# Embedding tables and a small MLP: nine fields looked up by one-hot matmuls instead of eight, with another start, another last group and another end

**Trace summary.** The page is one execution under the profiler, slowest core; times in us unless marked ns, Lnnn a source line. Parts: engine busy times, 40 slices in busy tenths (PEclk is TensorE's granted clock), DMA queues, the critical chain, the costliest instruction groups (busy, mean ns, idle before and its releaser), DMA issues.

```text
span 380.3 us, 5607 instructions
## 1 busy us (share of the span) xinstructions
PE 341.6 (90%) x1970; PEld 295.9 (78%) x1970; DVE 225.2 (59%) x582; ACT 237.4 (62%) x212; POOL 282.4 (74%) x299
## 2 busy tenths in 40 slices
PE   0559999999999999999999999999999999966574
PEld 0547887888788888888888878887888788956564
DVE  8345567466767657665767477657765766450222
ACT  1077686888667676888676757787877677720000
POOL 7777777777777777777777777777777777777770
PEclk9999999999999999999999999999999999995555
DMA  9899989635973398329923885269323333233331
GB/s 173 178 340 149 313 242 310 201 28 74 314 194 30 24 287 267 28 24 290 264 30 28 215 238 131 26 84 331 58 26 26 25 28 26 29 27 23 28 26 8
DMA packets 52549, 48.90 MB, mean 129 GB/s; under 512 B 17666, under 2 KB 46890, under 8 KB 51498
## 3 DMA queue, kind: packets, MB, share of 16 engines
q1 hardware_dynamic: 39040, 38.90, 33.4%
q0 software_dynamic: 9216, 9.46, 25.4%
q10 hardware_dynamic: 4266, 0.19, 1.0%
HBM read 48.38 MB, written 0.14 MB: 128 GB/s over the span
## 4 chain that ended last, share of the span: by engine, by line
PE 68%; POOL 14%; DVE 6%; issue 5%; DMA 5%; ACT 1%; POOLq 0%; DVEq 0%; ACTq 0%; SPq 0%
PE looked_ps L601 44%; PE projected_ps L589 18%; POOL emb L310 14%; PE hidden_ps L613 5%; DMA row_bc<-digits_dram 2%; DVE tableT L449 2%; DMA digits_dram<-digitsT 1%; DMA emb<-in_L_rec_tables,row_index 1%; DVE key L435 1%; DMA sparse_sb<-in_r_sparse_x 1%; DVE picked L482 1%; DVE embT L498 1%; ACT onehot L342 1%; PE last_ps L613 1%; DVE own L458 0%
## 5 line engine op out<-in xcount | busy, mean ns | idle before, releaser
L310 POOL DMA_INDIRECT emb<-in_L_rec_tables,row_index x288 | 279.6, 971 | 88.3 <-issue 87.1
L342 ACT ACTIVATE onehot<-key,bias 128x2048 fp32r<-128x2048 f16 x104 | 208.5, 2006 | 50.0 <-PE looked_ps L601 44.3
L601 PE MATMUL looked_ps<-onehot,parts 128*128 128x512 f32 x832 | 222.0, 408 | 11.8 <-ACT onehot L342 8.6
L601 PEld LDWEIGHTS looked_ps<-onehot,parts 128*128 128x128 f32 x832 | 148.2, 190 | 45.0 <-ACT onehot L342 8.8
L589 PEld LDWEIGHTS projected_ps<-w_bd,tableT 128*128 128x128 f32 x800 | 105.1, 195 | 16.6 <-DMA w_bd<-in_L_rec_tw 9.5
L589 PE MATMUL projected_ps<-w_bd,tableT 128*128 128x64 f32 x800 | 104.6, 275 | 9.5 <-DMA w_bd<-in_L_rec_tw 9.5
L458 DVE COPY own<-projected_ps 128x128 f32<-128x128 f32 (+1 forms) x104 | 29.7, 285 | 83.5 <-PE projected_ps L589 83.4
L449 DVE STREAM_TRANSPOSE tableT<-table 128x512 f32<-128x512 f32 (+1 forms) x104 | 70.7, 681 | 0.0
L350 ACT ACTIVATE parts<-diff 128x128 fp32r<-128x128 f32 (+1 forms) x104 | 31.5, 303 | 47.5 <-DVE diff L464 35.4
L471 DVE TENSOR_TENSOR parts<-diff,parts 128x128 fp32r<-128x128 f32 (+1 forms) x104 | 28.8, 277 | 27.1 <-ACT parts L350 27.1
L498 DVE STREAM_TRANSPOSE embT<-emb 128x512 f32<-128x512 f32 x36 | 25.3, 704 | 25.3 <-DMA emb<-in_L_rec_tables,row_index 25.3
(11 more groups left out here) (65 smaller groups left out, 30.6 us busy)
## 6 DMA issues: line engine op xcount, KB each, us to landing
table<-in_L_rec_tables SPq DMA_DIRECT2D x7, 3072.0 KB
row_bc<-digits_dram SPq DMA_DIRECT2D x8, 1024.0 KB
emb<-in_L_rec_tables,row_index POOLq DMA_INDIRECT x288, 3.5
h_bc<-digits_dram SPq DMA_DIRECT2D x8, 512.0 KB, 5.0
table<-in_L_rec_tables SPq DMA_DIRECT2D x1, 2048.0 KB
table<-in_L_rec_tables SPq DMA_DIRECT2D x1, 1024.0 KB, 6.9
table<-in_L_rec_tables SPq DMA_DIRECT2D x8, 53.0 KB
w_bd<-in_L_rec_tw SPq DMA_DIRECT2D x4, 72.0 KB, 9.0
```

Source lines behind the costliest of these rows:

```text
L310: pool.indirect_dma_start(out=emb[:, tg % BUFFERS, f, t4 * D:(t4 + 1) * D], out_offset=None, in_=rows_v, in_offset=bass.IndirectOffsetOnAx ...
L342: act.activation(onehot[:, j % SLOTS, :], key[:, s % 2, :], ACT.Sigmoid, bias=bias[:, g:g + 1], scale=STEEP).then_inc(onehot_ready, 1)
L601: last = pe.matmul(looked_ps[q][:, :], parts[:, j % SLOTS, part, :], onehot[:, j % SLOTS, q * BANK:(q + 1) * BANK], start=g == 0 and part ...
```

**Starting point.**

| What | Value |
|---|---|
| time, median of 3 | 381.31 us (381.3 to 382.01) |
| profiled execution: time, span | 382.1 us, 380.3 us |
| busy PE, ACT, DVE, POOL | 341.6, 237.4, 225.2, 282.4 us |
| chain that ended last, whole span | PE 68%, POOL 14%, DVE 6%, issue 5%, DMA 5% |
| lookup matmuls (L601), projection matmuls (L589) | 832 and 800 records |
| gathers (POOL, L310) | 288, mean 971 ns busy |
| one pick, one sum of a bank (DVE, 128x512) | mean 733 ns, 682 ns |
| granted clock of PE from 25 to 340 us, 340 to 350 us, 350 to 381 us | 1.00, 0.70, 0.50 of full speed |

**Computes.**

```python
def _L0_rec_ref(dense_x, sparse_x, tables, w1, b1, w2, b2, tw1, tb1, tw2, tb2):
    B, F, D, DENSE, CARD = (2048, 26, 64, 13, 12500)
    H_BOT, H_TOP = (8, 16)
    dense_out = jnp.maximum(dense_x @ w1 + b1, 0.0) @ w2 + b2
    emb = jax.vmap(lambda t, idx: t[idx], in_axes=(0, 1), out_axes=1)(tables, sparse_x)
    interaction = jnp.concatenate([emb.reshape(emb.shape[0], -1), dense_out], axis=1)
    logits = jnp.maximum(interaction @ tw1 + tb1, 0.0) @ tw2 + tb2
    return jax.nn.sigmoid(logits)
```

**Modification.**

- Nine fields are looked up and 17 gathered: 117 steps instead of 104, 272 gathers instead of 288. All field counts follow from `LOOKED_UP`.
- The 13th group of a table has 212 rows. Before, these were 53 partitions of four rows: four projection records and eight lookups of 128 rows of columns. Now the rows are laid out as 32 rows by 8; the transposes repeat them four times, and the four quarters hold the high and the low part for each of two halves of the partitions. A lookup of this step is one matmul of 64 rows in each bank, and its columns come from an equality on DVE (`last_columns`) instead of from the key. The banks are taken in the order 0, 2, 1, 3.
- The keys of the first field do not go through memory: DVE spreads its digits over a diagonal (`spread`), PE sums them into all partitions with a matrix of ones (`spread_digits`), ACT copies the group out, and DVE makes the key from PSUM. The digits of the other fields are computed and stored behind this (`other_digits`). The first field's weights and the first two groups of its table are loaded by transfers of their own; the loads of the dense part move from ACT's queue to SP's, and its step from 1 to 14. The first columns are made bank by bank.
- Picks, sums and the adds of the picked values go bank by bank at the end. The numbers of the formula that places the chunks are others.

```diff
@@ -36,7 +39,7 @@
     UNITS = QS * H_TOP
     LAST_TG = TGS - 1
-    LOOKED_UP = 8
+    LOOKED_UP = 9
     GATHERED = F - LOOKED_UP
     BUFFERS = 2
@@ -46,35 +49,45 @@
...
-    REST = (CARD - BLOCKS * BLOCK) // RUN
+    REST = CARD - BLOCKS * BLOCK
...
     GROUPS = -(-CARD // GROUP_ROWS)
+    WHOLE = GROUPS - 1
     STEPS = LOOKED_UP * GROUPS
+    HALVES = 2
+    HALF = P // HALVES
+    BANKS_HALF = BANKS // HALVES
+    ORDER = [half * BANKS_HALF + k for k in range(BANKS_HALF) for half in range(HALVES)]
...
-    FIRST_STEP, STEP, ADD, ISSUED, GATHER, LANDS = 20.0, 2.8, 0.9, 4.3, 1.26, 8.0
+    LO, G1, HH, E1, DIGITS = 0, 1, 2, 3, 4
...
+    FIRST_STEP, STEP, ADD, ISSUED, GATHER, LANDS = 12.0, 2.7, 0.9, 4.3, 1.26, 5.0
     chunk_of_step, taken = [], 0
     for j in range(STEPS):
         tg, pair = CHUNKS[min(taken, len(CHUNKS) - 1)]
         last_gather = (tg * T4 + T4 - 1) * GATHERED + PAIRS[pair][-1] + 1
-        here = taken < len(CHUNKS) and (j == 0 or chunk_of_step[-1] is None) \
+        here = taken < len(CHUNKS) and (j == 0 or tg == LAST_TG or chunk_of_step[-1] is None) \
             and FIRST_STEP + STEP * j + ADD * taken >= ISSUED + GATHER * last_gather + LANDS
         chunk_of_step.append(taken if here else None)
         taken += here
     late_chunks = range(taken, len(CHUNKS))
-    assert CHUNKS[taken][0] == LAST_TG
@@ -206,19 +242,21 @@
         result_ready = sem("result_ready")
         stored = sem("stored")
-        EARLY = 4
-        DENSE_STEP = 1
+        EARLY = (2, 6)
+        TABLE_LOADS = 3
+        DENSE_STEP = 14
         SUM_STEP = 1
         KEY_STEP = SUM_STEP + BANKS
+        LAST_COLUMNS_STEP = KEY_STEP + BANKS
         DENSE_WEIGHTS = 4 + 4 + 4
@@ -233,8 +271,9 @@
             def load_table(s, first=0):
                 rows = tables[GATHERED + s]
                 load_blocks(s, first, BLOCKS, table_loaded[s % 2])
-                sp.dma_start(table[0:REST, s % 2, BLOCKS, :],
-                             rows[BLOCKS * BLOCK:CARD, :].rearrange("(p r) d -> p (r d)", r=RUN))\
+                sp.dma_start(table_end[:, s % 2, 0:D], rows[BLOCKS * BLOCK:BLOCKS * BLOCK + P, :])\
+                  .then_inc(table_loaded[s % 2], DMA)
+                sp.dma_start(table_end[0:REST - P, s % 2, D:2 * D], rows[BLOCKS * BLOCK + P:CARD, :])\
                   .then_inc(table_loaded[s % 2], DMA)
...
             def load_rows(s):
-                load_digits(s, 0, 2, row_bc[:, s % 2, :, :, :], rows_loaded[s % 2])
+                load_digits(s, 0, 2, row_bc[:, :, :, :], rows_loaded)
...
+            def load_ends(s):
+                for half in range(HALVES):
+                    of = digits_dram[s:s + 1, 1, half * 2 * BANKS_HALF * BANK:(half + 1) * 2 * BANKS_HALF * BANK]\
+                        .to_broadcast([HALF, 2 * BANKS_HALF * BANK]).rearrange("p (q k n) -> p q k n", k=2, n=BANK)
+                    sp.dma_start(e_bc[half * HALF:(half + 1) * HALF, :].rearrange("p (q n) -> p q n", n=BANK),
+                                 of[:, :, 1, :]).then_inc(ends_loaded, DMA)
             sp.dma_start(sparse_sb[:, :], sparse_v).then_inc(sparse_loaded, DMA)
-            load_blocks(0, 0, EARLY * GROUP_BLOCKS, early_loaded)
+            load_blocks(0, 0, EARLY[0] * GROUP_BLOCKS, early_loaded[0])
+            sp.wait_ge(w_first_zeroed, 1)
+            looked_weights(sp, 0, (0, 1), weights_first)
+            looked_weights(sp, 1, (0, 1), weights_first)
+            load_blocks(0, EARLY[0] * GROUP_BLOCKS, EARLY[1] * GROUP_BLOCKS, early_loaded[1])
             sp.wait_ge(w_zeroed, 1)
-            looked_weights(sp, 0)
-            looked_weights(sp, 1)
+            for q in range(QS):
+                looked_weights(sp, q, (1, LOOKED_UP), weights_looked)
+            sp.wait_ge(rest_zeroed, 1)
+            load_table(0, EARLY[1] * GROUP_BLOCKS)
             sp.wait_ge(digits_turned, 1)
             sp.dma_start(digits_dram.rearrange("s k (p j) -> p (s k) j", p=P),
                          digitsT[:, :].rearrange("p (k j) -> p k j", j=SUB)).then_inc(digits_stored, DMA)
-            sp.wait_ge(rest_zeroed, 1)
             sp.wait_ge(digits_stored, DMA)
-            load_rows(0)
-            load_table(0, EARLY * GROUP_BLOCKS)
+            sp.wait_ge(key_ready, BANKS)
+            load_rows(1)
+            load_ends(0)
             load_h(0)
-            load_rows(1)
+            load_table(1)
+            load_h(1)
+            sp.wait_ge(dense_zeroed, 2)
+            sp.dma_start(dense_sb[:, :, 0:DENSE], dense_v).then_inc(dense_loaded, DMA)
...
             for s in range(2, LOOKED_UP):
-                sp.wait_ge(key_ready, (s - 1) * BANKS)
+                sp.wait_ge(key_ready, s * BANKS)
                 load_rows(s)
+                sp.wait_ge(last_columns_ready, s - 1)
+                load_ends(s - 1)
                 sp.wait_ge(tableT_ready, (s - 1) * GROUPS)
                 load_table(s)
                 sp.wait_ge(picked_ready, (s - 1) * BANKS)
                 load_h(s)
+            sp.wait_ge(last_columns_ready, LOOKED_UP - 1)
+            load_ends(LOOKED_UP - 1)
...
         @block.scalar
         def _(act):
             act.wait_ge(zero_ready, 1)
             act.activation(warm_up[:, :], zero[:, :], ACT.Sigmoid)
-            act.wait_ge(w_zeroed, 1)
-            looked_weights(act, 2)
-            looked_weights(act, 3)
-            act.wait_ge(dense_zeroed, 2)
...
-            act.wait_ge(bias_ready, 1)
+            act.wait_ge(w_first_zeroed, 1)
+            looked_weights(act, 2, (0, 1), weights_first)
+            looked_weights(act, 3, (0, 1), weights_first)
+            def take_group(n):
+                act.wait_ge(group_in_psum, n + 1)
+                act.activation(row_bc[:, ORDER[n], G1, :], (hidden_ps, last_ps)[n % 2][:, :], ACT.Copy)\
+                   .then_inc(group_taken, 1)
+            def columns_of(j, cols, made):
+                s, g = divmod(j, GROUPS)
+                act.activation(onehot[:, j % SLOTS, cols], key[:, s % 2, cols], ACT.Sigmoid, bias=bias[:, g:g + 1],
+                               scale=STEEP).then_inc(made, 1)
             def make_onehot(j):
...
+                columns_of(j, slice(0, B), onehot_ready)
             def high(j):
-                cols = blocks_of(j % GROUPS) * UNITS
-                act.wait_ge(diff_ready, j + 1)
+                g = j % GROUPS
+                if 0 < g < WHOLE:
+                    act.wait_ge(diff_ready, differences(j))
+                    of = diff
+                else:
+                    act.wait_ge(taken_out, j + 1)
+                    of = own
...
-                act.activation(parts[:, j % SLOTS, 0, 0:cols], diff[:, j % 2, 0:cols], ACT.Copy)\
-                   .then_inc(high_ready, 1)
-            for j in range(LEAD):
-                high(j)
-            for j in range(LEAD):
-                make_onehot(j)
+                act.activation(parts[:, j % SLOTS, 0, :], of[:, j % 2, :], ACT.Copy).then_inc(high_ready, 1)
+            for n in range(BANKS):
+                take_group(n)
+            high(0)
+            act.wait_ge(bias_ready, 1)
+            for n, q in enumerate(ORDER):
+                act.wait_ge(key_ready, n + 1)
+                columns_of(0, slice(q * BANK, (q + 1) * BANK), first_columns if n < BANKS - 1 else onehot_ready)
+            high(1)
+            make_onehot(1)
@@ -382,109 +456,156 @@
                 dve.wait_ge(dve_step, done[0])
             dve.memset(zero[:, :], 0.0).then_inc(zero_ready, 1)
-            dve.memset(w_bd[:, GATHERED * DBLKS:, :], 0.0).then_inc(w_zeroed, 1)
+            dve.memset(w_bd[:, GATHERED * DBLKS:(GATHERED + 1) * DBLKS, :], 0.0).then_inc(w_first_zeroed, 1)
+            dve.memset(ones16[:, :], 1.0)
...
-            last.then_inc(rest_zeroed, 1)
-            dve.wait_ge(sparse_loaded, DMA)
-            dve.wait_ge(base_ready, 1)
-            for a, b in ((0, 1), (1, TILES)):
...
+            dve.memset(w_bd[:, (GATHERED + 1) * DBLKS:, :], 0.0).then_inc(w_zeroed, 1)
...
+            dve.wait_ge(sparse_loaded, DMA)
+            dve.wait_ge(base_ready, 1)
+            index_rows(slice(0, 1), 1)
+            lo_i, g_i, h_i, e_i = (digit_i[:, k, :, :] for k in range(DIGITS))
+            looked = sparse_sb[:, :].rearrange("p (t f) -> p t f", f=F)[:, :, GATHERED:F]
+            link(dve.tensor_scalar(local_wrap[:, :, :], looked, 0.0, float(CARD), ALU.is_lt, ALU.mult))
+            link(dve.scalar_tensor_tensor(local_wrapped[:, :, :], looked, float(-CARD), local_wrap[:, :, :],
+                                          ALU.max, ALU.add))
+            link(dve.tensor_scalar(local[:, :, :].rearrange("p s (g t) -> p s g t", t=T4),
+                                   local_wrapped[:, :, :].rearrange("p (t g) s -> p s g t", t=T4),
+                                   float(CARD - 1), None, ALU.min))
+            dve.tensor_scalar(lo_i, local[:, :, :], P - 1, None, ALU.bitwise_and)
```

(210 more changed lines are left out.)

158 lines of the change are left out of this document (71 added, 87 removed).

**Effect.** Change in run time: +4.6%.

The changed kernel takes 398.76 us, the median of four executions (396.53 to 401.28); the kernel before 381.31 us. The ratio is 1.046 (95% interval 1.042 to 1.049): slower by 17.5 us, where 376 us was forecast. The profiled execution is the quickest of the four (396.5 us, span 394.7 us).

What follows compares the result with a forecast made beforehand. PE was taken to bound the kernel, POOL's gathers behind it: loop end 339.2 - 8.6 + 34.5 = 365 us, plus 10.5 us less the first pick's overlap, span near 375.5 us; predicted 376.0 us, range 371.0 to 381.0.

Steps and rivals of the forecast that it cites:

- the end moves from the gathers to PE: End of the kernel: with sixteen fewer gathers, gathers no longer set the end and PE does.
- the last gather near 351 us: POOL: 288 gathers filled 4.4 to 371.4 us at 1.27 us each; sixteen fewer end near 351 us.
- three terms of PE's sum: PE's start (8.6 us won), loop (34.5 us added) and end behind the loop (10.5 us less the first pick's overlap).
- The start, "8.6 us won": First lookup: spreading digits on PE brings it to about 12 us; 8.6 us counted as won, an estimate.
- The loop, "+34.5 us": PE's loop: added steps and field adds less shorter last groups, 36.5 us or 32.5 us with overlap; 34.5 us taken.
- Twelve full steps: PE's loop: twelve more full steps at 2.79 us add 33.5 us.
- field adds: PE's loop: twelve more field adds at 0.43 us move into it, 5 us.
- the term of the last groups: Last group of each field: 1.8 us instead of 2.3; gives back 2 us, 4 us more if halves overlap.
- The end, "10.5 us": Behind the loop: picks, sums, last add, head, sigmoid and store, 10.5 us less the overlap of the first pick.
- The step from span to time: From the forecast span near 375.5 us to the forecast time of 376 us.
- The strongest case on the other side, 383 us: VectorE's added digit work leaves a start gain of only 3 us and halves do not overlap: 383 us; slower given 0.12.

**Why the prediction was wrong.**

**The main cause of the outcome is the ninth field: it puts more onto PE than it takes off the end.** The kernel before with nine fields looked up, and nothing else changed, took 400.2 us against 382.4 us; the changed kernel with eight fields took 382.2 us; the full change takes 398.8 us. Sixteen gathers fewer bring the last one from 370.4 to 351.1 us, but PE's last lookup goes from 339.2 to 380.4 us. Before, that last lookup lay 41 us ahead of the end of the span, behind which the gathers stood. The ninth field costs PE about 36 us (its twelve full steps of 2.74 us alone are 32.9 us), and PE has its own end behind the lookups, 14.3 us of picks, sums, adds, head and store: together 50 us. With 3.0 us of chunks that moved into the loop and 5.1 us of half clock, less 3.1 us won at the start, this is about the 14.4 us by which the span grew.

**That the end moves from the gathers to PE was right,** and so was the last gather near 351 us. Each of the three terms of PE's sum was then too small. The forecast span was 375.5 us, only 4.8 us below that of the kernel before; the measured one is 394.7 us. A chunk is here a set of gathered rows that PE multiplies and adds; two fields meet where the last group of one and the first lookup of the next follow each other.

- **The start, "8.6 us won": 3.1 us.** The forecast took the whole wait of 8.6 us ahead of the first lookup as won. The third lookup begins at 27.69 us instead of 30.79 us. Spreading the first field's digits on PE did bring the first lookup forward, by 3.7 us, to 19.78 us and not to 12 us: the third projection stands ahead of it in PE's order and waited for DVE, and up to about 24.5 us PE's matmuls took nearly twice as long as later (eight lookups 3.76 us instead of 2.09 us). With that projection's table transposed earlier the first lookup came at 17.14 us, the second at 23.80 instead of 24.90 us, since DVE's digits of the other fields hold the next table, and the third still at 27.56 us, since half clock took the rest. Error: 5.5 us.
- **The loop, "+34.5 us": +44.3 us.** From the third to the end of the last lookup it was 308.4 us and is 352.7 us. Twelve full steps are 32.9 us (forecast 33.5), seven more field adds, of the fourteen that could move into the loop, 3.0 us (forecast 5, for twelve). What failed is the term of the last groups, forecast to give back 2 to 6 us: the matmuls did shrink, from 1.9 to 0.7 us, as with the overlap of halves, but PE gave the time back as waits for DVE's transpose and pick. Without its chunks (0.86 us each) a field in mid-loop takes 36.0 to 37.2 us where the clock stays full, against 35.9 to 36.7 us before. Three half-clock stretches add 3 x 1.7 = 5.1 us; they were in no term. So the last groups and their waits add 44.3 - 32.9 - 3.0 - 5.1 = 3.3 us instead of giving back 2 to 6 us. Error of the whole term: 9.8 us.
- **The end, "10.5 us": 14.3 us.** Two chunks were left behind the lookups, and the adds and these chunks ran at half clock, as the end of the kernel before already did. Error: 3.8 us.

The step from span to time, 0.5 us in the forecast (375.5 to 376 us), is 1.8 us in both traces.

**The clock is the part of the loop that no row of the kernel before could show as a cost,** since there the loop ran at full clock throughout. With matmuls that nobody reads put into PE's idle places where fields meet, the changed kernel took 391.7 us instead of 398.8 us. The Trainium skill, page "TensorE: Matmul & The Clock Gate", section "Why this matters for your kernels", asks to leave no idle gaps between bursts of matmuls; the gaps that it warns of are longer than those that brought the clock down here, two waits that leave PE without matmuls for 0.7 to 1.0 us each within 3 us. The measurement decides: gaps of that size can be enough, in three of six such places of one trace. They need not be: the same two waits, 0.67 and 1.00 us, were followed by half clock at 302 us and by full clock at 142 us, and what decides between the two stays open. The section "Part 3: Packing small matmuls — row/col tiling" of the same page says that matmuls on different row groups run side by side, and the 0.66 us for four lookups of 64 rows agree: four in a row at 0.24 us would be 0.96 us.

**The rest of the change gained nothing that shows.** With nine fields the kernel takes 400.2 us without it and 398.8 us with it, both 1.046 times the kernel before. With eight fields its last lookup came 4.8 us later than in the kernel before (344.0 against 339.2 us), with about 10 us lost to half clock in the loop, and only the later end of the gathers hid it. An equal time there does not mean that these parts cost PE nothing.

**The strongest case on the other side, 383 us, had the start right and little else.** It counted 3 us of start, which is what was measured, but supposed that halves would not overlap. What it lacked was that shorter matmuls turn into waits, and that waits cost clock. What stays open is the last 9 us between the kernel with filled gaps (391.7 us) and the kernel before: by the rows it is the ninth field's steps again, and a ninth field with a better start and no late chunk was not tried.

**What to carry to other kernels.**

When work is moved from the engine that sets the end to another, compare that engine's whole end time with the old one, its tail included: here 41 us lay between PE's last lookup and the old end, and 36 us of work with a 14 us tail do not fit in there. A matmul group that gets shorter saves only as much as the engine feeding the next group has ready; read, for the step in question, what the other engines do meanwhile. On PE such new waits can count twice, because waits of about a microsecond can cost another 1.7 us at half clock. And a part of a change that costs nothing while another engine sets the end can still have made its own engine later: look at when that engine's last instruction ends, not only at the time.

**What the runs showed of the hardware.**

- Idle gaps of PE of 0.7 to 1.0 us, two within 3 us, were followed by a stretch at half clock in three of six meetings of fields without a chunk in the changed kernel, in four of six in the kernel with eight fields, and in one of six in the single execution with the earlier transpose. All these stretches but one last 3.4 us. Filler matmuls in the gaps removed all of them in the traced execution. With one gap of 0.5 to 0.6 us per field, as in the kernel before, there was none.
- The one longer stretch, with eight fields, lasted from 222.6 to 232.8 us, although PE had matmuls without a gap from 223.5 us on.
- A half-clock stretch also followed 1.6 us of small matmuls (1 and 32 rows, 64 to 192 columns) with PE never idle, at 46 us of the kernel with nine fields alone. In the kernel before the same matmuls, at 42.2 us, were followed by none.
- Four lookups of 64 rows by 512 columns on alternate halves of the partitions took 0.66 us, eight of 128 rows 1.93 us.
